# Two gather passes of a graph network: which landed tile a step waits for, and where the edge attributes are added

**Profiler page.** One profiled execution on the slowest core, in us unless ns is written; L12 is line 12 of the kernel. 1 busy time (PEld: TensorE's weight loads), 2 busy tenths in 40 slices (PEclk: granted clock), 3 DMA queues, 4 the chain that ended last, 5 costly groups with the idle time before them and its releaser, 6 DMA issues. The chain is left out here.

```text
span 10160.5 us, 177010 instructions
## 1 busy us (share of the span) xinstructions
PE 6998.5 (69%) x25668; PEld 5261.7 (52%) x25669; DVE 5852.9 (58%) x22752; ACT 2071.9 (20%) x8101; POOL 7061.2 (69%) x7052
## 2 busy tenths in 40 slices
PE   2767676664556888888865555555567788878785
PEld 2555555553335666666643343333345566656664
DVE  8777777776984444444455555555554444444443
ACT  4344444442110000000002222222211111111112
POOL 0677777776865777777737777777726777777773
PEclk8555555555555555555555555555565555555556
DMA  7333333334752222222212222222203333333333
GB/s 110 95 105 105 107 103 107 103 107 138 212 161 53 54 54 52 54 53 53 54 29 59 52 54 54 53 53 54 52 14 85 76 76 76 77 79 76 76 77 26
DMA packets 441017, 782.84 MB, mean 77 GB/s; under 512 B 192010, under 2 KB 220330, under 8 KB 439855
## 3 DMA queue, kind: packets, MB, share of 16 engines
q1 hardware_dynamic: 209502, 487.65, 17.0%
q0 software_dynamic: 216064, 278.76, 12.4%
q10 hardware_dynamic: 14544, 8.74, 0.6%
HBM read 634.79 MB, written 139.85 MB: 76 GB/s over the span
## 5 line engine op out<-in xcount | busy, mean ns | idle before, releaser
L1194 POOL DMA_INDIRECT arena<-node_table,idx x3328 | 3152.9, 947 | 1193.1 <-issue 723.8
L1139 PE MATMUL banks<-arena,onehot 128*128 x7040 | 2476.9, 470 | 1279.2 <-ACT arena L1180 547.9
L1139 PEld LDWEIGHTS banks<-arena,onehot 128*128 128x128 f32 x7040 | 1754.5, 311 | 1938.9 <-issue 1798.2
L1310 POOL DMA_INDIRECT arena<-node_table,arena x1760 | 1771.9, 1007 | 561.3 <-issue 434.3
L909 POOL DMA_INDIRECT sorted_edges<-arena,idx x1664 | 1626.5, 977 | 616.1 <-issue 575.6
L854 PE MATMUL banks<-arena,onehot 128*128 x3520 | 1121.2, 428 | 570.8 <-DVE onehot L803 556.0
L1092 DVE TENSOR_SCALAR onehot<-iota_row,block_base,edge_tables 128x128 f32<-128x128 f32 x3520 | 1255.5, 359 | 381.4 <-PE banks L1139 298.1
L1100 DVE TENSOR_TENSOR arena<-arena,banks 128x65 f32 (+1 forms) x3520 | 897.3, 255 | 907.8 <-PE banks L1139 891.4
L854 PEld LDWEIGHTS banks<-arena,onehot 128*128 128x128 f32 x3520 | 882.1, 313 | 799.5 <-issue 795.8
L1286 PE MATMUL banks<-arena 128*128 128x64 f32 x3520 | 1214.2, 448 | 0.0
L1281 PE MATMUL banks<-arena 128*64 128x65 f32 x3520 | 842.9, 343 | 485.0 <-ACT arena L1297 478.0
(11 more groups left out here) (284 smaller groups left out, 6363.4 us busy)
## 6 DMA issues: line engine op xcount, KB each, us to landing
arena<-sorted_edges SPq DMA_DIRECT2D x440, 524.0 KB, 3.7
arena<-in_attr_t SPq DMA_DIRECT2D x208, 512.0 KB, 3.6
arena<-row_keys SPq DMA_DIRECT2D x110, 512.0 KB, 4.9
arena<-in_attr_pairs SPq DMA_DIRECT2D x104, 512.0 KB
arena<-node_table,idx POOLq DMA_INDIRECT x3328, 2.5
arena<-node_table,arena POOLq DMA_INDIRECT x1760, 2.5
sorted_edges<-arena,idx POOLq DMA_INDIRECT x1664, 2.4
node_table<-arena SPq DMA_DIRECT2D x3, 3136.0 KB, 8.8
```

The costliest lines, as they stand in the source:

```text
L1139: nc.tensor.matmul(to, m.onehot[:, j % 4, :], rows, start=True, stop=True).then_inc(s["summed"], 1)
L1194: nc.gpsimd.indirect_dma_start(slot(j), None, m.table, bass.IndirectOffsetOnAxis(ap=m.idx[:, j:j + 1], axis=0)).then_inc(gathered[j % 32], 16)
L1310: nc.gpsimd.indirect_dma_start(slots[:, j % SLOTS, 0:D], None, m.table, bass.IndirectOffsetOnAxis(ap=rec_i[:, j % SLOTS, REC_DST:REC], axis=0)
```

**Old kernel.**

| | before |
|---|---|
| time, median of 3 | 10157.51 us (10152.67 to 10159.92) |
| profiled execution | 10162.25 us, its span 10160.5 us |
| PE / DVE / ACT / POOL busy | 6998.5 / 5852.9 / 2071.9 / 7061.2 us |
| gathers of both passes (POOL) | 3152.9 us for 3,328, idle before them 1193.1 us |
| steps' matmuls (PE) | 2476.9 us, 7,040 records for 3,520 steps |
| TensorE's granted clock | 0.52 of full speed |

**Reference program.**

```python
# second layer (first gather pass)
h = features * (deg_out ** (-0.5))[:, None] @ weight
rst = jax.ops.segment_sum(h[src], dst, num_segments=n_nodes)
rst = rst * (deg_in ** (-0.5))[:, None] + bias
...
# third layer (second gather pass)
msg = jax.nn.relu(x[src] + edge_attr)
agg = jax.ops.segment_sum(msg, dst, num_segments=x.shape[0])
h = x + agg
```

**Change tried.** A step no longer waits for tile k. VectorE reads from the plan the tile of the last of eight steps, once per eight, and waits for the count of landed tiles (the semaphore `message`) ahead of its one-hot matrices; TensorE waits for them alone. In the first pass ScalarE now counts the landed tiles, in the second it counts them as it applies Relu. In the second pass the attributes are loaded twice, once into the ring's slots themselves, and the gather adds to what lies there; VectorE's addition is gone. GpSimd waits for the attributes, and once per eight gathers for an older count of landed tiles.

```diff
--- before.py
+++ after.py
@@ -1062,8 +1062,9 @@
                         sp.dma_start(m.gram_ring[c % 2], a["attr_t"][:, bass.ds(i * (RING * D) + c * (CH * D), CH * D)]
                                      ).then_inc(attr_in[c % 2], 16)
                     else:
-                        sp.dma_start(m.third_ring[:, 1, c * CH * D:(c + 1) * CH * D],
-                                     a["attr_t"][:, bass.ds(i * (RING * D) + c * (CH * D), CH * D)]).then_inc(attr_in[c], 16)
+                        for part in range(2):
+                            sp.dma_start(m.third_ring[:, part, c * CH * D:(c + 1) * CH * D],
+                                         a["attr_t"][:, bass.ds(i * (RING * D) + c * (CH * D), CH * D)]).then_inc(attr_in[c], 16)
 
         @block.vector
         def _(dve):
@@ -1080,13 +1081,6 @@
             v.sem_inc(s["added"], SLACK)
             v.sem_inc(s["onehot"], EARLY)
 
-            def add_attr(i, j):
-                c = j // CH
-                dve.wait_ge(gathered[j % 32], i * (RING // 32 * 16) + j // 32 * 16 + 16)
-                if j % CH == 0:
-                    dve.wait_ge(attr_in[c], i * 16 + 16)
-                v.tensor_tensor(slot(j), slot(j), m.third_ring[:, 1, j * D:(j + 1) * D], ALU.add).then_inc(s["sum"], 1)
-
             def match(base, j, tiles, blocks):
                 dve.wait_ge(s["summed"], base + j - 3 + SLACK)
                 v.tensor_scalar(m.onehot[:, j % 4, :], m.iota_row[:, :], m.block_base[:, bass.ds(blocks[j], 1)],
@@ -1104,10 +1098,11 @@
                 for j in range(units + 2):
                     if j < units:
                         if j % 8 == 0:
+                            last = bounded_values(nc, ENG.DVE, plan[32:33, bass.ds(base + j + 7, 1)], TP - 1)[0]
                             blocks += group(nc, ENG.DVE, plan, 0, base + j, SPARE - 1)
                             tiles += group(nc, ENG.DVE, plan, 1, base + j, TP - 1)
-                        if i is not None and layer == 2:
-                            add_attr(i, j)
+
+                            dve.wait_ge(s["message"], last + 1 + EARLY)
                         match(base, j, tiles, blocks)
                     if j >= 2:
                         add_block(base, j - 2, blocks)
@@ -1151,9 +1146,6 @@
                                                 skip_group_check=True)
                         if j % CH == CH - 1:
                             done.then_inc(s["grammed"], 1)
-                        pe.wait_ge(gathered[j % 32], i * (RING // 32 * 16) + j // 32 * 16 + 16)
-                    else:
-                        pe.wait_ge(s["message"], ahead(i * RING + j, EARLY))
                     step(i * RING, j, numbers[j % 8])
 
             with pe.Fori(0, ROUNDS) as i:
@@ -1176,9 +1168,13 @@
                               ACT.Copy).then_inc(s["blank"], 1)
                 with act.Fori(0, ROUNDS) as i:
                     for j in range(RING):
-                        act.wait_ge(s["sum"], i * RING + j + 1 + 2 * CH)
+                        act.wait_ge(gathered[j % 32], i * (RING // 32 * 16) + j // 32 * 16 + 16)
                         a_.activation(slot(j), slot(j), ACT.Relu).then_inc(s["message"], 1)
             else:
+                with act.Fori(0, ROUNDS) as i:
+                    for j in range(RING):
+                        act.wait_ge(gathered[j % 32], i * (RING // 32 * 16) + j // 32 * 16 + 16)
+                        act.sem_inc(s["message"], 1)
                 act.wait_ge(s["gram_done"], 1)
                 a_.activation(m.gram[:, 0:D], m.psum[GRAM][0:D, 0:D], ACT.Copy)
 
@@ -1188,12 +1184,17 @@
                 for j in range(RING):
                     if j % CH == 0:
                         pool.wait_ge(idx_in[j // CH], i * 16 + 16)
+                        if layer == 2:
+                            pool.wait_ge(attr_in[j // CH], i * 32 + 32)
+
+                    if j % 8 == 0:
+                        pool.wait_ge(s["message"], i * RING + j + 8 - 32 + EARLY)
 
                     pool.wait_ge(s["summed"], i * RING + j + NB - RING + SLACK)
                     settle(pool)
                     nc.gpsimd.indirect_dma_start(slot(j), None, m.table,
-                                                 bass.IndirectOffsetOnAxis(ap=m.idx[:, j:j + 1], axis=0)
-                                                 ).then_inc(gathered[j % 32], 16)
+                                                 bass.IndirectOffsetOnAxis(ap=m.idx[:, j:j + 1], axis=0),
+                                                 compute_op=ALU.add if layer == 2 else ALU.bypass).then_inc(gathered[j % 32], 16)
 
 
 def gather_by_source(nc, m):
```

**Estimate beforehand.** The prediction took GpSimd, which issues the gathers, to bound both middle layers. From 10157.5 us it took 128 us for the shorter pass ends and added 5 us for the later start: 10034 us, range 10010 to 10170.

**After the run.** Slower: a run takes 8.5% more time than it did.

| | before | after |
|---|---|---|
| time, median of 8 | 10155.9 us (10150.87 to 10160.3) | 11016.05 us (11011.64 to 11021.73) |
| ratio, 95% interval | 1 | 1.0848 (1.0836 to 1.086) |
| POOL busy, share of the span | 7061.2 us, 69% | 7980.9 us, 72% |
| DVE busy | 5852.9 us | 5578.9 us |

What follows compares the result with a forecast made beforehand.

Steps and rivals of the forecast that it cites:

- the adding gather was charged nothing: Second pass: the sum, 10157.5 - 128 + 5, has no term for a dearer gather issue; a tile costs 1.25 us.
- the strongest way to a slower kernel: Second pass: adding gather costs GpSimd 0.12 us more on each of 1,664 tiles, 200 us, giving 10235 us; slower: chance 0.24.
- GpSimd bounds both passes: Both middle layers: 947 ns issue plus 0.30 us gap make 1.25 us a tile, about 2,080 us a layer.
- 96 steps after the last gather are on the path: Ends of both passes: steps left after the last gather take 72 and 76 us; 62 and 66 us come off.
- The steps do fit under the gathers: Both passes: 1,760 steps fit under the gathers at 9.5 us per eight; eight need 8.6 us (first), 5.68 us (second).
- the second copy of the attributes delays the second pass by about 5 us: Start of the second pass: loading the attributes a second time delays its first gather by about 5 us.
- the new waits of GpSimd cost little: GpSimd's queue: its two new waits are met long before and cost little.
- VectorE's add is off the path: VectorE: losing its add and gaining one register load per eight steps are both off the path.

**Why the prediction missed, step by step.**

**The failed step: the adding gather was charged nothing.** The prediction's sum took the gathers of the changed second pass at the price of the plain form, 1.25 us a tile, and named a dearer issue only as the strongest way to a slower kernel, with 0.12 us as its size. The adding form cost 0.59 us more: in the second pass an issue went from 950 ns to 1,543 ns, and the stretch from the first to the last gather from 2086.2 to 3072.7 us. That is the main cause of the outcome: +986.5 us in a kernel that became 860 us slower. With only the gather's addition taken out of the changed kernel, so that the attributes are missing from its messages, it took 10009.17 us beside 10136.74 us for the kernel before on the same chip; with the adding gather put into the kernel before (the attributes loaded twice and awaited by GpSimd, VectorE's addition out, the steps' old waits kept), 11123.79 us. The form was priced by the plain one although GpSimd was taken to be the bound, so that each 0.1 us was worth 166 us. The range ended at 10170 us, which allowed for 0.08 us of it, less than the rival's own 0.12 us, though slower had a chance of 0.24.

**That GpSimd bounds both passes** held. Before, an issue and its gap make 1.25 us in either pass, whatever ended the gap of 0.30 us. After, in the second pass, they make 1.84 us, and TensorE waited 1931.2 us of 2900 for one-hot matrices that themselves waited for landed tiles.

**That 96 steps after the last gather are on the path** held, and the size was nearly right: 62 and 66 us were to come off at the ends of the two passes, and 66.1 and 69.6 us did. The prediction had put 72 and 76 us between the last gather's start and the last addition, where 75.3 and 79.6 us passed; by its own times the first is already 73.7 us. The kernel before with the new wait in its first pass alone became 64 us faster. The steps do fit under the gathers: in the first pass TensorE is now busy 1768.46 us of the 2080.30 us of gathers and one group of eight is left when they end; in the second pass with a plain gather, 10.5 us are left after the last gather's start.

**That the second copy of the attributes delays the second pass by about 5 us** held (4.0 us), and so did that the new waits of GpSimd cost little: the gap before a gather stays at 0.30 us, and the changed kernel with a plain gather, which has them all, issues every 1.25 us.

**That VectorE's add is off the path** held too. Before, it is this row of the page, with more idle time ahead of it than work:

```profile
L1088 DVE TENSOR_TENSOR arena<-arena 128x64 f32<-128x64 f32 x1664 | 390.0, 234 | 909.4 <-DMA arena<-node_table,idx 793.0
```

On one chip, the second pass took 2083.7 us from its first to its last gather with VectorE's add in place (the kernel before with the new wait in its first pass alone), and 2079.1 us without it (the changed kernel with a plain gather). So taking the add away won 5 us at most in that stretch. What the move bought is order: in the kernel before, the add of tile k stands in VectorE's queue ahead of step k and ties the two together, and without it the second pass can wait for the tile that it uses. The shorter end was worth 69.6 us, and the gathers cost 986.5 us.

### Why the issue is dearer

The traces say where and how regularly, not what GpSimd does inside. One thing speaks against a transfer that holds the issue back: the first adding gather, with 90.28 us of idle time before it and no gather under way, takes 1.59 us, and all later ones of the pass take 1.53 to 1.61 us, while earlier gathers are still to land. That points to work inside the issue. The transfer also comes in more pieces: the software queue's packets went from 216,064 to 402,432 for the same megabytes (queue, packets, MB, share of 16 engines' span; before, after, and after with a plain gather):

```profile
q0 software_dynamic: 216064, 278.76, 12.4%
```

```profile
q0 software_dynamic: 402432, 278.76, 14.6%
```

```profile
q0 software_dynamic: 216064, 278.76, 11.4%
```

402,432 - 216,064 = 186,368 = 112 x 1,664, so each adding gather moves its 128 rows in 112 packets more than the plain one, on average. Stretches in which this queue holds nothing but the second pass's gathers say the same: 51,040 packets for 1,595 gathers before, 226,003 for 1,571 after, 32 and 144 each. 278.76 MB in all three: the bytes are the same, only the pieces are smaller. The median landing, 2.5 us from the issue in the second pass before, is 3.1 us after.

The Trainium skill, Perfetto Trace Analysis, section "DMA Instruction — SWDGE (GPSIMD)", says that the profiled time of such an instruction ends when its descriptors are generated, not when the data has moved. By that rule the 0.59 us pass before the last descriptor is made. The trace agrees that an issue ends before its data is there: the last gather's ends at 8363.71 us and its Relu can begin only at 8366.27 us. The Trainium skill, Collectives: The Full Stack, section "The bandwidth ceiling: the fold count and why AG ≠ RS ≠ AR", says of a reduce-scatter that its add reads two sources and takes a read descriptor for each, where the copy of an all-gather takes one. The trace shows more and smaller pieces here, but the queue's megabytes are the same in all three rows, so a second read is not seen in it. Whether the time goes by rows, by packets or by a fixed part was not tried.

**What to carry to other kernels.**

Before work is moved from an engine with slack to another, ask what the engine that bounds the stage must do for it: 234 ns a tile of an engine with idle time were bought with 593 ns of the bottleneck. When the bounding instruction changes its form, its old duration is no price; a run with the new form alone would have given it before anything else was added up. And a wait should name the data that the step uses: a step that waits for a tile up to 96 places later leaves all of those steps for the end, here 66 and 70 us for two passes. The first of them needed no new form of the gather and came for one more register load per eight steps and a count of the landed tiles.

**What the runs showed of the hardware.**

An indirect gather of 128 rows of 256 bytes took GpSimd 0.94 us as a copy and 1.54 us with an addition in the transfer, with the gap of 0.30 us the same in both. The adding form also made 112 packets more per gather, and its median landing was 3.1 us from the issue, not 2.5. The 54 MB more of attributes did not hold up the plain gather: beside the doubled loads it stayed at 946 ns. What the packets alone cost was not measured.
